# Sum matrix from 32 loaded columns, and six warm-up products on TensorE

**Profiler page.** The page is one execution under the profiler, slowest core; times in us unless marked ns, Lnnn a source line. Parts: engine busy times, 40 slices in busy tenths (PEclk is TensorE's granted clock), DMA queues, the critical chain, the costliest instruction groups (busy, mean ns, idle before and its releaser), DMA issues.

```text
span 227.6 us, 2477 instructions
## 1 busy us (share of the span) xinstructions
PE 206.2 (91%) x1088; PEld 74.1 (33%) x1088; DVE 85.0 (37%) x106; ACT 24.7 (11%) x62; POOL 3.0 (1%) x12
## 2 busy tenths in 40 slices
PE   7499999999999999999999999999799998987800
PEld 3155556443434333323232232322222312222200
DVE  2000010000000100148579484894942866554910
ACT  2000020000011000213120121202201300111000
POOL 0000040000000000000000000000000000000000
PEclk9889999999999999999999999999859999799555
DMA  6999999999999999999999999999999999999995
GB/s 221 433 428 441 409 475 420 420 418 464 409 449 400 441 446 403 443 443 441 415 412 420 432 435 428 423 432 429 432 432 419 438 429 429 449 420 449 412 426 245
DMA packets 5626, 95.65 MB, mean 420 GB/s; under 512 B 624, under 2 KB 624, under 8 KB 624
## 3 DMA queue, kind: packets, MB, share of 16 engines
q1 hardware_dynamic: 3456, 60.82, 62.8%
q10 hardware_dynamic: 2160, 34.69, 35.8%
HBM read 61.95 MB, written 33.55 MB: 420 GB/s over the span
## 4 chain that ended last, share of the span: by engine, by line
PE 63%; DMA 21%; DVE 11%; ACT 1%; issue 0%
PE y_ps L223 25%; DVE xs L478 10%; PE bx_ps L262 9%; DMA out_y<-xs 9%; DMA xs<-in_x 8%; PE m_ps L293 8%; PE y_ps L308 8%; PE y_ps L215 7%; DMA head_sb<-in_head 4%; PE m_ps L284 2%; PE y_ps L216 2%; PE bx_ps L269 1%; PE y_ps L244 1%; ACT m_sb L423 1%; DVE g_scaled L468 0%; PE y_ps L235 0%
## 5 line engine op out<-in xcount | busy, mean ns | idle before, releaser
L478 DVE TENSOR_TENSOR xs<-y_ps,xs 128x1024 f32<-128x1024 f32 x64 | 75.1, 1219 | 39.6 <-PE y_ps L308 39.4
L223 PE MATMUL y_ps<-xs,head_sb 128*128 128x512 f32 x128 | 57.5, 598 | 0.0
L308 PE MATMUL y_ps<-xr,m_sb 16*128 16x512 f32 x256 | 46.0, 680 | 2.4 <-ACT m_sb L423 1.4
L262 PE MATMUL bx_ps<-xs,b_sb 128*32 128x512 f32 x256 | 34.1, 635 | 1.6 <-DMA xs<-in_x 1.6
L223 PEld LDWEIGHTS y_ps<-xs,head_sb 128*128 128x128 f32 x128 | 23.5, 190 | 30.9 <-issue 30.9
L293 PE MATMUL m_ps<-up_sb,g_scaled 128*16 128x512 f32 x256 | 30.0, 602 | 0.2 <-DVE g_scaled L468 0.2
L308 PEld LDWEIGHTS y_ps<-xr,m_sb 16*128 16x128 f32 x256 | 14.6, 192 | 28.7 <-DVE xs L478 14.3
L215 PE MATMUL y_ps<-xs,head_sb 128*128 128x512 f32 x32 | 18.0, 647 | 2.9 <-DMA head_sb<-in_head 2.9
L458 DVE TENSOR_REDUCE neg_max<-m_ps 128x1 f32<-128x8 f32 x8 | 1.3, 159 | 40.5 <-PE m_ps L275 40.5
L262 PEld LDWEIGHTS bx_ps<-xs,b_sb 128*32 128x32 f32 x256 | 6.9, 113 | 24.5 <-issue 24.5
L293 PEld LDWEIGHTS m_ps<-up_sb,g_scaled 128*16 128x16 f32 x256 | 7.1, 99 | 22.2 <-issue 21.1
(11 more groups left out here) (34 smaller groups left out, 41.6 us busy)
## 6 DMA issues: line engine op xcount, KB each, us to landing
out_y<-xs ACTq DMA_DIRECT2D x12, 2048.0 KB, 20.1
xs<-in_x SPq DMA_DIRECT2D x4, 4096.0 KB, 24.9
xs<-in_x SPq DMA_DIRECT2D x8, 2048.0 KB, 18.6
xs<-in_w_main SPq DMA_DIRECT2D x4, 2048.0 KB, 26.2
xs<-in_w_main SPq DMA_DIRECT2D x2, 4096.0 KB, 19.9
out_y<-xs ACTq DMA_DIRECT2D x2, 4096.0 KB, 18.8
xs<-in_w_gq SPq DMA_DIRECT2D x4, 1280.0 KB, 12.5
up_sb<-in_up SPq DMA_DIRECT2D x1, 4096.0 KB, 29.8
```

What stands on the lines that cost most here:

```text
L223: mm = nc.tensor.matmul(y_ps[:, j * S:(j + 1) * S], a_sb[:, n, :], w_ring[:, at, j * S:(j + 1) * S], start=(n == 0), stop=(n == C - 1))
L262: mm = nc.tensor.matmul(bx_ps[at:at + TILE, :], b_sb[:, b, c * R:c * R + TILE], chunks(b, c), start=(c < 4), stop=(c >= C - 4))
L308: mm = nc.tensor.matmul(y_ps[:, bank * S:(bank + 1) * S], m_sb[rows, b % 2, i * P:(i + 1) * P], xr[rows, b % 2, :], start=True, stop=True)
L478: nc.vector.tensor_tensor(at, y_ps[:, pair:pair + 2 * S], at, ALU.add).then_inc(y_added, 1)
```

**Old kernel.**

| what | value |
|---|---|
| time, median of 3 runs | 229.34 us (228.69 to 229.39) |
| profiled execution: time, span | 229.4 us, 227.6 us |
| TensorE busy | 206.2 us (91%) |
| VectorE busy | 85.0 us (37%) |
| ScalarE busy | 24.7 us (11%) |
| DMA | 95.65 MB, mean 420 GB/s over the span |
| chain that ended last | PE 63%, DMA 21%, DVE 11%, ACT 1% |

**Reference program.**

```python
# x: (8, 512, 2048); A: (8, 2048, 16); B: (8, 16, 2048); ids: (8,)
def cond(x, A, B, ids):
    Bx = einsum('bni,bri->bnr', x, B[ids])
    return einsum('bnr,bor->bno', Bx, A[ids])

def ffn(x, W_org, lora_down, lora_up, lora_keys, Wq):   # 8 experts, rank 64, K = 128
    base = einsum('bsi,oi->bso', x, W_org)
    q = einsum('bi,ki->bk', x.mean(axis=1), Wq)
    coeffs = softmax(einsum('bk,ek->be', q, lora_keys) / sqrt(K))
    h = einsum('bsi,eir->bser', x, lora_down)
    delta = einsum('be,bser,ero->bso', coeffs, h, lora_up)
    return base + delta

y = x + ffn(cond(x, A, B, ids), W_org, lora_down, lora_up, lora_keys, Wq)
```

**Patch.** The head carries 32 columns of the sum matrix instead of 128, so it is 96 columns narrower (2113 instead of 2209). VectorE copies the 32 columns four times into a new tile of its own, after `pick` and before it waits for the gq chunks, and the first `add_quarters` waits for that copy. The warm-up on TensorE is six products of zeros instead of three.

```diff
--- before.py
+++ after.py
@@ -29,7 +29,7 @@
     KE = up.shape[1]
     ER = KE * P
     K = GW - ER
-    E = HW - AW - P - R - 1 - NB
+    E = HW - AW - TILE - R - 1 - NB
     LAST = NB - 1
     HALVES = 9
     WHOLE = 4
@@ -64,10 +64,11 @@
         wat = sb("wat", [P, NB, P])
         pick = sb("pick", [P, NB, R])
         g_scaled = sb("g_scaled", [P, KE, R])
-        sum_sb = head_sb[:, AW:AW + P]
-        keys_sb = head_sb[:, AW + P:AW + P + E]
-        row_sb = head_sb[:, AW + P + E:AW + P + E + R]
-        adapter_sb = head_sb[:, AW + P + E + R:AW + P + E + R + 1]
+        sum_one = head_sb[:, AW:AW + TILE]
+        keys_sb = head_sb[:, AW + TILE:AW + TILE + E]
+        row_sb = head_sb[:, AW + TILE + E:AW + TILE + E + R]
+        adapter_sb = head_sb[:, AW + TILE + E + R:AW + TILE + E + R + 1]
+        sum_sb = sb("sum_sb", [P, P // TILE, TILE])
         ids_i = head_sb[:, HW - NB:HW].bitcast(I32)
         ids_f = sb("ids_f", [P, NB])
         ka = sb("ka", [P, NB, E])
@@ -110,6 +111,7 @@
         zeros_set = sem("zeros_set")
         pad_set = sem("pad_set")
         ids_cast = sem("ids_cast")
+        sum_set = sem("sum_set")
         pick_set = sem("pick_set")
         gq_used = sem("gq_used")
         p_mm = sem("p_mm")
@@ -266,7 +268,9 @@
 
             def add_quarters(b):
                 pe.wait_ge(xq_done, b + 1)
-                nc.tensor.matmul(bx_ps[:, :], sum_sb, xq[:, :], start=True, stop=True).then_inc(x_mm, 1)
+                if b == 0:
+                    pe.wait_ge(sum_set, 1)
+                nc.tensor.matmul(bx_ps[:, :], sum_sb[:, :, :].rearrange("p n m -> p (n m)"), xq[:, :], start=True, stop=True).then_inc(x_mm, 1)
 
             def scores(b):
                 pe.wait_ge(wide_done, b + 1)
@@ -311,7 +315,7 @@
                     mm.then_inc(y_mm, 1)
 
             pe.wait_ge(zeros_set, 1)
-            for i in range(3):
+            for i in range(6):
                 nc.tensor.matmul(m_ps[:, :], xq[:, 0:P], xq[:, :], start=True, stop=True)
             for c in range(C):
                 gq_chunk(c)
@@ -487,6 +491,8 @@
             nc.vector.scalar_tensor_tensor(pick[:, :, :], ids_f[:, :].unsqueeze(2).broadcast_to([P, NB, R]),
                                            adapter_sb, row_sb.unsqueeze(1).broadcast_to([P, NB, R]),
                                            ALU.is_equal, ALU.mult).then_inc(pick_set, 1)
+            nc.vector.tensor_copy(sum_sb[:, :, :],
+                                  sum_one.unsqueeze(1).broadcast_to([P, P // TILE, TILE])).then_inc(sum_set, 1)
             dve.wait_ge(gq_used, C)
             nc.vector.tensor_copy(q_sb[:, :], q_ps[:, 0:K]).then_inc(q_copied, 1)
             dve.wait_ge(wat_mm, 1)
@@ -548,13 +554,13 @@
 
         return t.reshape(-1, C // 4, 4, P).transpose(0, 2, 1, 3).reshape(-1, D)
 
-    consts = np.zeros((P, P + E + R + 1), np.float32)
-    consts[:, P:P + E] = keys.T
+    consts = np.zeros((P, TILE + E + R + 1), np.float32)
+    consts[:, TILE:TILE + E] = keys.T
     for row in range(P):
         if row % TILE < R:
-            consts[row, row % TILE:P:TILE] = 1
-        consts[row, P + E + row % R] = 1
-        consts[row, P + E + R] = row // R
+            consts[row, row % TILE] = 1
+        consts[row, TILE + E + row % R] = 1
+        consts[row, TILE + E + R] = row // R
     gq = np.concatenate([down.transpose(1, 0, 2).reshape(D, E * RE), Wq.T], axis=1)
 
     a_rows = A.reshape(NA, C, P, R).transpose(2, 1, 0, 3).reshape(P, C * NA * R)
```

**Estimate beforehand.** The prediction took full DMA engines as the bound, with TensorE nearly full too. From 229.3 us it took 0.1 us for 48 KB less and perhaps 0.1 us for evener traffic, giving 229.1 us, range 228.3 to 229.7 us.

**After the run.** The edit hardly moved the run time (+0.17%).

The changed kernel takes 229.75 us (median of 22 runs, 229.21 to 230.27), the kernel before 229.30 us in the runs beside it (median of 22, 228.69 to 229.79). The ratio is 1.0017, 95% interval 1.0010 to 1.0025: 0.4 us slower, small, and clear of the noise.

The account below looks back on a forecast made before the run.

Parts of the forecast that it names:

- the main cause: Whole kernel: DMA engines full from 5 to 224 us, 95.65 MB being 222 us, so TensorE's gain hardly reaches the end.
- the small rest: At the end of the kernel: 0.2 us faster, from 48 KB less to load and perhaps evener traffic.
- The start: First chunks on TensorE: clock rises within six warm-up products, gaining about 2 us; if not, 2.4 us lost.
- The lead ends in a wait for x: Store and load of x, 125 to 163 us: a lead of TensorE ends in a wait there; no cost given.
- the smaller head: Load at the start: head 96 of 2209 columns smaller, 48 KB, worth 0.1 us.
- evener traffic: DMA transfers: perhaps 0.1 us gained from a more even flow.
- a store 2.4 us later is still in time: Tail: about 3.5 MB still to move at 216.9 us, so a store 2.4 us late costs nothing.
- a way to a loss: Early loads' end: warm-up at low clock, first store 2.4 us late, queues dry 1 us, 230.3 us; slower given 0.09.

**Why the prediction was wrong.**

The forecast was 229.1 us, no real change, with a range up to 229.7 us; measured were 229.75 us against 229.30 us. It had the main cause right and the sign of the small rest wrong.

**The main cause of the outcome: the DMA engines set the end, so TensorE's 1.8 us buy nothing.** With a further 1.05 MB less to load than in the changed kernel, and as many products, the kernel took 226.9 us against 229.4 us for the kernel before (ratio 0.9893, interval 0.9878 to 0.9909). At the 430 GB/s of the trace 1.05 MB are 2.4 us, and with the 0.05 MB (0.1 us) that the change itself takes off they are the 2.5 us measured; the last stores moved by another amount, they were issued 4.5 us sooner than in the changed kernel. The reverse was seen with six warm-up products and the head left as before: the last stores were issued 1.4 us later than in the kernel before (213.81 against 212.40 us), and the profiled span was 227.3 us against 227.6 us. The Trainium skill, DMA: Bandwidth & Descriptors, section "Where 436 GB/s comes from", gives 435 GB/s as the ceiling of the SBUF ports and says that between HBM and SBUF the HBM side, at about 358 GB/s, binds instead. The 431 GB/s that the traces show in full windows (140 to 150 us before, 219 to 222 us in both) agree with the first figure and not with the second.

**The start: right.** The clock was expected to rise within the six warm-up products, and TensorE to gain 2 us. The twelve records took 7.74 us, ended 0.2 us ahead of the head, and the lead was 1.8 us from 27 us on. The copy on VectorE took 0.22 us and nothing waited for it. The Trainium skill, TensorE: Matmul & The Clock Gate, section "What's actually happening", says that the throttled clock is the default and that activity releases it; the trace agrees, with record starts 0.85 to 1.02 us apart at first and 0.43 us apart from the seventh on.

**The lead ends in a wait for x: right in kind, wrong in place and without its cost.** The prediction looked for that wait at 125 to 163 us. It came at 103.85 us: x landed at 105.2 us, though its load was issued 1.8 us sooner than in the kernel before, where it landed at 104.9 us and was needed at 105.6 us. TensorE waited 1.47 us and then ran at half clock (eight records of Bx took 1.93 us instead of 1.06), which turned a lead of 1.8 us into a lag of 2.6 us at the third store. A wait was counted as harmless.

**The step that failed: a shift of TensorE was given no price in traffic, and the traffic was even put 0.1 us better.** The sum was 229.3 us less 0.1 us for the smaller head and 0.1 us for evener traffic. It held no term for what an earlier or later TensorE does to the transfers, because the DMA engines read as full and "a store 2.4 us later is still in time". Of the last stores that held as far as it was tried: issued 1.4 us late, they did not make the end later (the 227.3 us above). But full engines did not move the same amount whatever TensorE did. With TensorE held back by four products, 3.4 us, the last stores were issued just as late, at 213.84 us, and the kernel took 230.47 us (ratio 1.0048, interval 1.0033 to 1.0063). Its DMA engines moved 405 GB/s instead of 423 from 100 to 120 us, and 379 instead of 426 from 122 to 130 us, at shares of 0.97 and 1.01: 0.8 and 0.9 us of traffic in the profiled execution, its slowest, that were not made up. In the trace of the changed kernel it was 397 GB/s from 122 to 130 us, 0.5 us of traffic. In both, the store queue ran empty near 125 us, and packets of the load took up to 1.3 us instead of 0.61. In place of -0.2 us came +0.4 us. The prediction had a way to a loss, a first store so late that the queues run dry for 1 us, at 230.3 us. In the changed kernel the first store came 1.8 us sooner instead; the kernel with TensorE held back, whose first store came 4.3 us late, shows a loss of that size (230.47 us).

**What is shown of the 0.4 us, and what is open.** The three kernels with the lead had ratios of 1.0017 (the change), 1.0013 (six warm-ups with the full head) and 1.0019 (the wait at 104 us filled with products), all clear of 1. The two with the narrow head and the copy but without the lead had 1.0004 (six warm-ups, the lead spent on products of zeros at 27 us; 0.9992 to 1.0016) and 1.0010 (three warm-ups; 1.0001 to 1.0019). This points to the lead rather than to the head or the copy, but it is not shown: the intervals overlap, and a part of the size of 0.1% may be the head's. How the lead does it is open. The obvious way, half clock after the wait, late third store, empty store queue, long packets, accounts for 0.54 us in the profiled execution of the changed kernel. But with the idle time filled, none of these was in the trace (424 GB/s, third store at 119.57 us), and the median was still 229.77 us against 229.36 us. There and with the full head the lead was lost later, in a wait for x of 2.88 us before 164 us (1.59 us in the kernel before), and the last stores came 1.05 and 1.4 us late, which by the 227.3 us above need not cost time. Each kernel has one profile, and these two are of faster executions than their medians: 229.64 us where five of 11 took 230.06 to 230.43 us, and 229.14 us, the fastest of 11. What the slower ones do differently no trace here shows; with the idle time filled, their mean granted clock was no lower (0.933 to 0.953 against 0.933 to 0.946).

**What to carry to other kernels.**

Where the DMA share stays near 1.0 from the first load to the last store, price a change by its bytes first: here 1.1 MB (lora_up's quarter and the narrower head) were worth 2.5 us and 1.8 us of TensorE nothing. Before crediting a lead, look for the next transfer that the leading engine needs and how much it has to spare (0.7 us here); past that it becomes a wait, and the wait can cost the clock. And where loads and stores are issued as the compute frees their places, a shift of the compute can cost traffic: here it did when TensorE was held back by 3.4 us (1.1 us), and in the profiled execution of the changed kernel, with TensorE ahead (0.5 us). Read the GB/s beside the share, and see whether one of the two queues runs empty.

**What the runs showed of the hardware that was not expected.**

A DMA share of 1.00 did not mean full rate: from 122 to 130 us the share was 1.00 at 426 GB/s in the kernel before, and 1.01 at 397 and 379 GB/s in two others. Where the loads had just restarted and the store queue ran empty, the load's 16 KB packets took up to 1.31 us beside 0.61 us; store packets alone, between 117.3 and 122.1 us in the kernel before, stayed at 0.61 to 0.65 us. Why is not known from these runs. The Trainium skill, DMA: Bandwidth & Descriptors, section "Queues, rings and completion order", says that the queues of the two issuing engines have their rings on the same 16 DMA engines, which take turns between them; the trace agrees, with 51.1% and 48.4% of the engines' time for the load and the store queue from 122 to 130 us in the kernel before, and 67.8% and 32.0% in the changed kernel, where the store queue ran empty for 2 of these 8 us.
